# Weighted values by segment: 64-row products in two halves of the array, batches in pairs, odd batches with their segments swapped

### What does this kernel compute?

```python
sigma_q = elu(qq) + 1.0; sigma_k = elu(kk) + 1.0
att_dot = softmax(where(causal_mask, qq @ kk.T / scale, -inf)) @ vv
att_mem = sigma_q @ mem / (sigma_q @ z)
delta   = vv - sigma_k @ mem / (sigma_k @ z);  mem_new = mem + sigma_k.T @ delta
att     = beta * att_mem + (1.0 - beta) * att_dot;   out = att @ Wo
```

### Which lines change?

The four batches of a step become two pairs (`HP = 2`), and in every odd batch the segments swap places: its queries of segment 1 go to partitions 0 to 63 and those of segment 0 to 64 to 127. Weights of two batches stand side by side (`weights`: pair, three groups of 64 columns: linear, late segment, early segment), with no zero blocks. A pair is transposed by two instructions (128 and 64 columns), and one batch's product becomes two, each 64 rows deep: `far` on v of segment 1 (64 columns, bank 7) and `near` on v of segment 0 (128 columns, bank 5). VectorE's and ScalarE's operations take the new shapes, three fills at the start go, and `att_done` becomes two semaphores. The core of the diff (buffer shapes, semaphores and PSUM views are left out):

```diff
             def near_weights(n):
-                act.activation(weights_t[0:SEG, :, 0:3:2, :], t_ps[0:SEG, :, :].rearrange("p b (g s) -> p b g s", g=2),
-                               ACT.Copy).then_inc(wt_near_ready, 1)
+                act.activation(weights_t[0:SEG, :, :, :], t_ps[0:SEG, :, :, :], ACT.Copy).then_inc(wt_near_ready, 1)
...
-                act.wait_ge(att_done, n + 1)
-                for i in range(2):
-                    out = att[:, 2 * i:2 * i + 2, :, bass.ds(h, 1), :].rearrange("p b g h s -> p (h b) g s")
-                    act.activation(out, att_ps[i][:, :, 0:2, :], ACT.Copy, scale=gate[:, 1, bass.ds(h, 1)]).then_inc(att_ready, 1)
+                act.wait_ge(near_done, n + 1)
+                act.activation(att_of(h, 0), near_ps[:, :, 1, :], ACT.Copy, scale=gate[:, 1, bass.ds(h, 1)]).then_inc(att_ready, 1)
+                act.wait_ge(far_done, n + 1)
+                act.activation(att_of(h, 1), far_ps, ACT.Copy, scale=gate[:, 1, bass.ds(h, 1)]).then_inc(att_ready, 1)
...
-            dve.memset(sums[:, :, :], 1.0).then_inc(fills_ready, 1)
-            dve.memset(weights_t[:, :, :, :], 0.0).then_inc(fills_ready, 1)
-            dve.memset(weights[:, :, :, :], 0.0).then_inc(fills_ready, 1)
...
-                dve.tensor_reduce(sums[SEG:P, 1, :], lin_ps[SEG:P, :, :], AX.X, ALU.add)
+                dve.tensor_reduce(sums[:, HB:HB + HP], lin_ps, AX.X, ALU.add)
...
-                for seg in range(2):
-                    rows = slice(seg * SEG, (seg + 1) * SEG)
-                    dve.tensor_tensor(weights[rows, :, seg, :], probs[rows, :, :],
-                                      inv[rows, 0, :].unsqueeze(2).to_broadcast([SEG, HB, SEG]), ALU.mult)
-                dve.tensor_tensor(weights[SEG:P, :, 0, :], lin_ps[SEG:P, :, 0:SEG],
-                                  inv[SEG:P, 1, :].unsqueeze(2).to_broadcast([SEG, HB, SEG]), ALU.mult).then_inc(weights_ready, 1)
+                dve.tensor_tensor(weights[:, :, 1:3, :], probs[:, :, :, :],
+                                  inv[:, 0:HB].rearrange("p (j g) -> p j g", j=HP).unsqueeze(3).to_broadcast([P, HP, 2, SEG]),
+                                  ALU.mult)
+                dve.tensor_tensor(weights[:, :, 0, :], lin_ps[:, :, 0:SEG],
+                                  inv[:, HB:HB + HP].unsqueeze(2).to_broadcast([P, HP, SEG]), ALU.mult).then_inc(weights_ready, 1)
...
-                dve.tensor_copy(weights_t[SEG:P, :, 0:2, :].rearrange("p b g s -> p b (g s)"), t_ps[SEG:P, :, :]).then_inc(wt_ready, 1)
+                dve.tensor_copy(weights_t[SEG:P, :, 0:2, :], t_ps[SEG:P, :, 0:2, :]).then_inc(wt_ready, 1)
...
             def add_memory(h, n):
-                for i in range(2):
-                    dve.wait_ge(att_ready, n * 2 + i + 1)
-                    out = att_of(h, i, 1)
-                    last = dve.scalar_tensor_tensor(out=out, in0=att_ps[i][:, :, 2, :], scalar=gate[:, 0, bass.ds(h, 1)],
-                                                    in1=out, op0=ALU.mult, op1=ALU.add)
+                dve.wait_ge(att_ready, n * 2 + 2)
+                out = att_of(h, 1)
+                dve.scalar_tensor_tensor(out=out, in0=near_ps[:, :, 0, :], scalar=gate[:, 0, bass.ds(h, 1)],
+                                         in1=out, op0=ALU.mult, op1=ALU.add).then_inc(memory_added, 1)
...
+                    for seg in (b % 2, 1 - b % 2):
-                        last = pe.matmul(soft_ps[at, b, :], q_sb[:, b, at], k_sb[:, b, at], start=False, stop=True,
-                                         skip_group_check=True)
+                        last = pe.matmul(soft_ps[queries_at(b, seg), b // 2, 1 - seg, :], q_sb[:, b, at], k_sb[:, b, at],
+                                         start=False, stop=True, skip_group_check=True)
...
-                    last = pe.matmul(lin_ps[SEG:P, b, :], sigma[:, 0, b, 0:SEG], sigma[:, 1, b, :], start=True, stop=True)
+                    last = pe.matmul(lin_ps[queries_at(b, 1), b // 2, :], sigma[:, 0, b, 0:SEG], sigma[:, 1, b, :], start=True, stop=True)
...
-                for b in range(HB):
-                    last = pe.transpose(t_ps[:, b, :], weights[:, b, :, :].rearrange("p g t -> p (g t)"), c.ident[:, :])
+                for j in range(HP):
+                    flat = weights[:, j, :, :].rearrange("p g t -> p (g t)")
+                    pe.transpose(t_ps[:, j, 0:2, :].rearrange("p g s -> p (g s)"), flat[:, 0:2 * SEG], c.ident[:, :])
+                    last = pe.transpose(t_ps[0:SEG, j, 2:4, :].rearrange("p g s -> p (g s)"), flat[:, 2 * SEG:3 * SEG], c.ident[:, :])
...
-                    last = pe.matmul(att_ps[b // 2][:, b % 2, :, :], v_sb[:, s.slot, b, cols], weights_t[:, b, :, :],
+                    far = pe.matmul(far_ps[:, b, :], v_sb[SEG:P, s.slot, b, cols], weights_t[SEG:P, b // 2, late_place(b), :],
+                                    start=True, stop=True)
+                    step_between = 1 if b % 2 == 0 else 3
+                    both = slice(late_place(b), late_place(b) + step_between + 1, step_between)
+                    near = pe.matmul(near_ps[:, b, :, :], v_sb[0:SEG, s.slot, b, cols], weights_t[0:SEG, b // 2, both, :],
                                      start=True, stop=True)
```

More of the change, by code:

```diff
@@ L22 @@
 HB = 4
+HP = HB // 2
 HALVES = B // HB
@@ L152, in attention_phase @@
     sigma = sb("a_sigma", [P, 2, HB, SEG + 1], F32)
[L153 to L161, removed]
+    row_max = sb("a_row_max", [P, HP, 2], F32)
+    shifted = sb("a_shifted", [P, HP, 2, SEG], F32)
+    probs = sb("a_probs", [P, HP, 2, SEG], F32)
+    sums = sb("a_sums", [P, HB + HP], F32)
+    inv = sb("a_inv", [P, HB + HP], F32)
+    weights = sb("a_weights", [P, HP, 3, SEG], F32)
+    weights_t = sb("a_weights_t", [P, HP, 4, SEG], F32)
     att = sb("a_att", [P, HB, 2, H, SEG], F32)
@@ L171, in attention_phase @@
     q_ps, k_ps = c.bank[0], c.bank[1]
[L172 to L176, removed]
+    soft_ps = c.bank[2][:, 0:HB * SEG].rearrange("p (j g t) -> p j g t", j=HP, g=2)
+    lin_ps = c.bank[3][:, 0:HP * (SEG + 1)].rearrange("p (j t) -> p j t", j=HP)
+    t_ps = c.bank[4][:, :].rearrange("p (j g s) -> p j g s", j=HP, g=4)
+    near_ps = c.bank[5][:, :].rearrange("p (b g s) -> p b g s", b=HB, g=2)
+    far_ps = c.bank[7][:, 0:HB * SEG].rearrange("p (b s) -> p b s", b=HB)
     v_ps = c.bank[6].rearrange("p (b n) -> p b n", b=2)
@@ L231, in by_offset, with queries_at, late_place, att_of @@
         return t[:, b % 2, :].rearrange("p (c n r) -> p c n r", c=H, r=SEG // H)
-    def att_of(h, i, seg):
-        return att[:, 2 * i:2 * i + 2, seg, bass.ds(h, 1), :].rearrange("p b h s -> p (h b) s")
+    def queries_at(b, seg):
+        low = (b + seg) % 2 == 0
+        return slice(0, SEG) if low else slice(SEG, 2 * SEG)
+    def late_place(b):
+        return 1 - b % 2
+    def att_of(h, seg):
+        return att[:, :, seg, bass.ds(h, 1), :].rearrange("p b h s -> p (h b) s")
     with nc.Block() as block:
@@ L758, in step @@
                 for b in range(HB):
-                    last = pe.matmul(att_ps[b // 2][:, b % 2, :, :], v_sb[:, s.slot, b, cols], weights_t[:, b, :, :],
+                    far = pe.matmul(far_ps[:, b, :], v_sb[SEG:P, s.slot, b, cols], weights_t[SEG:P, b // 2, late_place(b), :],
[3 more added lines that the diff above has]
+                    near = pe.matmul(near_ps[:, b, :, :], v_sb[0:SEG, s.slot, b, cols], weights_t[0:SEG, b // 2, both, :],
                                      start=True, stop=True)
-                last.then_inc(att_done, 1)
+                far.then_inc(far_done, 1)
+                near.then_inc(near_done, 1)
                 if not s.at(HALVES - 1, H - 1):
```

20 lines of the change are left out of this document (11 added, 9 removed).

### Where does the old version spend its time?

One profiled execution on the slowest core, in us unless ns is written; L12 is line 12 of the kernel. 1 busy time (PEld: TensorE's weight loads), 2 busy tenths in 40 slices (PEclk: granted clock), 3 DMA queues, 4 the chain that ended last, 5 costly groups with the idle time before them and its releaser, 6 DMA issues. The chain is left out here.

```text
span 593.5 us, 11050 instructions
## 1 busy us (share of the span) xinstructions
PE 525.9 (89%) x3807; PEld 416.9 (70%) x3816; DVE 360.2 (61%) x726; ACT 303.8 (51%) x739; POOL 164.3 (28%) x169
## 2 busy tenths in 40 slices
PE   2789999999899999999989899998529999999970
PEld 2678888888798888888769777776414666666650
DVE  6478878877855878788748366666551332333334
ACT  4556766677625667666673178888202222222220
POOL 5322222225401221223100207533011333333320
PEclk9989999999999999999999899999758999999995
DMA  9411111111000111110000394220200111111117
GB/s 269 134 51 55 54 52 47 41 53 54 23 33 19 40 51 53 53 53 18 1 2 1 124 421 166 72 72 2 72 18 25 47 53 44 44 53 44 44 36 212
DMA packets 20688, 40.17 MB, mean 68 GB/s; under 512 B 2592, under 2 KB 10800, under 8 KB 19632
## 3 DMA queue, kind: packets, MB, share of 16 engines
q1 hardware_dynamic: 17808, 33.31, 16.9%
q0 software_dynamic: 2240, 6.04, 3.3%
q10 hardware_dynamic: 608, 0.39, 0.3%
HBM read 34.62 MB, written 5.11 MB: 67 GB/s over the span
## 5 line engine op out<-in xcount | busy, mean ns | idle before, releaser
L300 POOL TENSOR_TENSOR a_qk_lo<-a_qk_raw,a_qk_hi 128x512 fp32r<-128x512 f32 x32 | 45.5, 1421 | 201.0 <-ACT a_qk_hi L344 201.0
L1535 PE MATMUL psum<-expert_w,e_x_cols 128*128 x184 | 89.2, 610 | 1.1 <-ACT e_x_cols L1367 1.1
L546 DVE TENSOR_TENSOR a_weights<-a_probs,a_inv 64x256 f32<-64x256 f32 x64 | 65.7, 1027 | 2.1
L1380 ACT ACTIVATE e_inner_hi<-psum 128x512 fp32r<-128x512 f32 x23 | 13.7, 597 | 91.4 <-PE psum L1543 91.4
L632 PE MATMUL psum<-a_xt_hi,a_qk_hi 128*128 128x512 f32 x128 | 54.3, 424 | 2.0 <-DVE a_xt_lo L504 2.0
L759 PE MATMUL psum<-a_weights_t,a_v 128*128 128x192 f32 x256 | 51.4, 345 | 3.4 <-issue 0.9
L1535 PEld LDWEIGHTS psum<-expert_w,e_x_cols 128*128 128x128 f32 x184 | 32.6, 196 | 25.9 <-issue 25.9
L632 PE MATMUL psum<-a_xt_hi,a_qk_lo 128*128 128x512 f32 x128 | 50.6, 396 | 0.0
L632 PE MATMUL psum<-a_xt_lo,a_qk_hi 128*128 128x512 f32 x128 | 50.5, 394 | 0.0
L937 ACT ACTIVATE x_probs<-psum,x_neg_max 128x128 f32<-128x128 f32 x128 | 45.4, 376 | 8.0 <-DVE x_neg_max L995 8.0
L759 PEld LDWEIGHTS psum<-a_weights_t,a_v 128*128 128x128 f32 x256 | 41.9, 194 | 7.9 <-DVE a_weights_t L558 4.9
(11 more groups left out here) (221 smaller groups left out, 1285.5 us busy)
## 6 DMA issues: line engine op xcount, KB each, us to landing
a_qk_raw<-in_wqk SPq DMA_DIRECT2D x32, 256.0 KB, 2.7
expert_w<-in_expert_w SPq DMA_DIRECT2D x8, 1024.0 KB, 12.5
a_wv_raw<-in_wv SPq DMA_DIRECT2D x17, 256.0 KB, 2.8
x_xn_t<-in_expert_wo SPq DMA_DIRECT2D x8, 512.0 KB, 3.5
x_sb<-in_x SPq DMA_DIRECT2D x2, 512.0 KB, 4.6
x_k_t<-in_wo SPq DMA_DIRECT2D x1, 1024.0 KB, 10.3
x_v<-in_wo SPq DMA_DIRECT2D x1, 1024.0 KB, 12.8
xn_dram<-xn SPq DMA_DIRECT2D x1, 1024.0 KB, 4.4
```

The lines of the kernel that those rows point to most:

```text
L300: pool.tensor_tensor(qk_lo[:, slot, :], qk_raw[:, slot, :], qk_hi[:, slot, :], ALU.subtract).then_inc(qk_lo_ready, 1)
L546: dve.tensor_tensor(weights[rows, :, seg, :], probs[rows, :, :], inv[rows, 0, :].unsqueeze(2).to_broadcast([SEG, HB, SEG]), ALU.mult)
L1535: last = pe.matmul(h_ps[slot][i], x_cols[:, slot, k, :], c.expert_w[:, bass.ds(at + (i * KD + k) * M, M)], start=k == 0, stop=k == KD - 1)
```

### How fast was the old version?

| | |
|---|---|
| median of 3 runs | 596.59 us (594.94 to 596.8) |
| the profiled execution's own time | 595.28 us |
| its span, first to last instruction | 593.5 us |
| granted clock of TensorE, mean | 0.959 |
| attention stage, steps with their outputs | to about 330 us of the span |
| TensorE busy | 525.9 us (89%) |
| VectorE, ScalarE, GpSimd busy | 360.2, 303.8, 164.3 us |

### What happened to the run time?

Change in run time: -3.9%.

The changed kernel takes 572.99 us (median of 4 runs, 572.79 to 576.84), the kernel before 596.69 in the runs beside it (594.94 to 598.04): a ratio of 0.961, 95% interval 0.958 to 0.965. Forecast were 574 and a range of 567 to 588. The profiled execution took 573.09 us, its span is 571.2 against 593.5.

What follows compares the result with a forecast made beforehand. The prediction took TensorE, through the spacing of its instructions, to bound the attention. Terms -13.1 - 6.2 - 2.3 - 2.4 + 2.0 = -22.0 us from the profiled 595.28 gave 573.3, predicted as a median of 574; range 567 to 588.

Steps and rivals of the forecast that it cites:

- Part 1: Weighted values: products on the two row halves overlap, 1.09 in place of 1.50 us; -0.41 a step, -13.1 us.
- no overlap: Rival: 64-row products of the weighted values do not overlap, 1.48 against 1.42 us a block; 587 us, chance 0.10.
- loads set the pace: Rival: sixteen stationary loads of 128 columns pace the weighted values, block 2.0 us; about 602 us, chance 0.05.
- Part 2: Linear scores: four products go in turn to both halves and overlap; -0.20 a step in 31 steps, -6.2 us.
- in turn: Reason given for the linear scores' gain: products alternate between both halves, in the order of the softmax scores.
- Part 3: Transposes: four remain four, two with 64 columns of output, no shape change paid; 0, bounds 0 to 0.8 a step.
- the prediction's own mark: Sign at the transposes: labels of 128*64 together with longer times would show the forecast of 0 there wrong.
- Part 4: Copies of transposed weights: VectorE's shrinks from 512 to 256 columns, ScalarE's is late next; -0.10 in 23 steps, -2.3 us.
- Part 5: VectorE's weights: one instruction instead of two, through before GpSimd's line 300 begins; six transpose waits go, -2.4 us.
- Part 6: ScalarE is late next in three steps where it also splits output weights; +2.0 us, bounds 0 and 3.

Runs made afterwards that it cites:

- run 1: Changed kernel with all four far products (64 columns) first, then all four near products (128 columns), instead of alternating: 591.42 us.
- run 5: Changed kernel with the near product narrowed from 128 to 64 moving columns, leaving the linear part out of the sum: 582.09 us.
- run 7: Changed kernel with all four linear products written to the upper 64 rows instead of two to each half; output not the reference's: 581.66 us.
- run 2: Changed kernel with the linear products in batch order 0, 2, 1, 3, so two on the same half follow each other: 572.84 us.
- run 6: Changed kernel with ScalarE's near copy of the transposed weights in two halves of 256 columns, with a wait for each: 570.54 us.
- run 3: Changed kernel with VectorE's product of probabilities and reciprocals again as two instructions of 64 rows: 577.99 us.
- run 9: Kernel before the change, with fifteen 512-column filler products into a free bank ahead of the first step's transposes: 595.40 us, ratio 0.998.
- run 4: Changed kernel with six added 512-column products into an unread bank before the output products of each half: 570.09 us.
- run 8: Changed kernel with eight 512-column filler products ahead of each output projection and the near copy in two halves: 567.18 us, ratio 0.951 to the kernel before.
- run 10: Changed kernel with the 64-column near product, plus filler ahead of the first transposes, the 31st step's weighted values and each output projection: 570.34 us.

### Why was the prediction right, step by step?

*Part 1 (weighted values, -0.41): right to the hundredth.* 1.50 became 1.09. Run 1 gives it up again when the order is changed. The price was taken from the cross attention's strips, and the same pace holds in both cases: an instruction every 0.11 us in each half. Two reasons beside it were wrong. It is not the length of the near products that sets the end, since half their columns change the block by 0.05 only (run 5). And the price of no overlap, 1.48, took 0.064 for a far product; at the 0.11 to 0.117 of run 1 it is about 1.9, so the rivals *no overlap* and *loads set the pace* are one, and the first would have cost far more than its 587 us.
The rival *loads set the pace* had half of the truth. The Trainium skill, "TensorE: Matmul & The Clock Gate", LDWEIGHTS, gives 107 ns for 128 columns; the measured 0.111 in each half, the same for 64 and 128 moving columns (run 5), agrees with it. The mistake would have been to add sixteen of them up, for 1.79: the loads of the two halves run side by side.

*Part 2 (linear scores, -0.20): right, a little more.* 0.61 became 0.38, not 0.41. Run 7 shows that it is the halves. The reason "in turn" was too strict (run 2).

*Part 3 (transposes, 0): right.* The pace is 0.11 from the first transpose to the mask, with labels of 128*128 and 128*64 in turn; 0.44 before and after. By the prediction's own mark (labelled 128*64 *and longer*) they are labelled so and not longer. The Trainium skill, "TensorEngine Tiling (Array Packing)", Restrictions, had been cited for it, that column tiling shuts out float32 transposes. These rows carry a label of half the columns all the same, and no change of shape is paid for; whether they run in the transpose mode that the page speaks of, no row says.

*Part 4 (copies, -0.10 in 23 steps): half.* From the softmax scores to the weighted values 0.74 became 0.69 in ordinary steps, -0.05: 1.2 in 23 steps in place of 2.3. In the longer kind it stayed at 0.83, for the sequencer's reason under run 6.

*Part 5 (VectorE's weights, -2.4): right in size, wrong in its cause.* The six waits are gone, and VectorE's product stands ahead of GpSimd's operation, as forecast. Timelines of the two engines:

```profile
98.21 0.43 DVE L553 TENSOR_TENSOR a_weights<-a_probs,a_inv 128x256 f32<-128x256 f32 x1
...
98.75 1.29 POOL L311 TENSOR_TENSOR a_qk_lo<-a_qk_raw,a_qk_hi 128x512 fp32r<-128x512 f32 x1 [4.54 <-ACT a_qk_hi L355]
```

But run 3 has two products and no such waits: it is enough that VectorE arrives earlier. The merging counts at the start, for 2.6 us of wait, and the prediction had put nothing there. It had the rows for it: line 546's longest case of 2.49 us, first start 27.0.
The Trainium skill, "SBUF — State Buffer", SBUF: two separate sides, says that an operation of VectorE with two inputs in SBUF and one of GpSimd that reads SBUF exclude each other for a whole instruction, and the one that starts first goes first. The rows agree: L553 takes 0.43 when it starts first and 1.45 when GpSimd is 0.12 us ahead.

*Part 6 (ScalarE's weight splits, +2.0): half.* The three steps have 0.98, 1.08 and 0.97 in place of 0.69: +0.96.

*What the sum left out.* The ordinary step came to 7.12 where 7.1 was said. Around the steps, three things were missing. The stretch up to the first transposes: -2.0, that is 2.6 of wait less some 0.6, since in the profiled execution after the change the 512-column products at the start keep a pace of 0.43 us until 16.87 in place of 15.35. The clock behind the first wait, which made the kernel before slow in its first step, -1.2 (9.40 to 8.21 us in run 9). The clock behind the waits for the attention's rounded values, +2.9 (run 4); that the shorter steps brought it on is not shown, since it also falls there in run 9 with the steps as they were. They come to -0.3. Parts 2, 4 and 6 were off by -0.8, +1.1 and -1.0, the first step's late copies took 0.5 (1.23 for 0.75 ahead of its weighted values) and two stretched blocks in part 6's steps 0.2 (1.21 for 1.09): all in all -0.3, from the forecast -22.0 to the span's -22.3. The steps were right; that the total was right to 1 us is luck.

Two sums of the prediction are off by a little: 573.3 and 1.3 are 574.6 and not 574, and in the rival *loads* the rest is -10.9 + 1, which makes 601 and not 602. Neither changes what was forecast.

What stays open: why the clock falls behind one wait and not behind another, and from run to run. The length of the wait alone does not decide. Ahead of the output products the clock fell with waits of 1.53 (run 7), 2.22 (run 9) and 2.27 us (runs 1 and 3), and stayed at 1.00 with 1.52 and 2.22 (the kernel before), 1.53 (run 9), 1.55 and 2.27 (run 6) and 1.89 (run 1). The runs do not give a rule; they show that products put into the wait keep the clock up (runs 4, 8, 9 and 10, at the places filled).

### What carries over to other kernels?

In this kernel products of 64 rows, or with 64 rows of output, that go to both halves of the array run two by two, and their price could be read from a place of the same trace where strips already alternate; load time counted for each half, not as a sum. A time that comes out as forecast does not prove the paces behind it (run 1), so read those too. After a change, look at the granted clock behind each wait that is left: waits of 1.76 and 2.38 us here cost another 1.4 or so each, and useless products that end before the waited-for data gave that back. The merged operation was worth something only where another engine shuts its own out for a whole instruction (run 3), so look at the longest case of a line, not only at its median.

### What did the runs show of the hardware beyond that?

- TensorE starts products of the other row half past three outstanding ones of the first (run 1: 96.13 ahead of 96.24, 96.35, 96.46). The Trainium skill, "TensorE: Matmul & The Clock Gate", Part 3, The mechanism, says that products start strictly in order; these rows don't agree.
- A transpose with 64 columns of output between whole ones has no price (0.11 us each, as whole ones).
- With the clock low behind the first wait, the first step takes 1.2 to 3.1 us longer (9.40 against 8.21 in run 9, 9.86 against 7.71 in run 3, 10.72 in run 5 against 7.61 in run 10). Eight 512-column products at 0.50 take 7.13 us in place of 3.70 (run 5, line 715).
- The clock can stay at 0.50 while TensorE is busy: 21.7 of 24 us from 278 to 302 in run 5.
